# Attention with 32-wide heads: per-pair softmax and transposes, scheduled three pairs ahead

## Chip, cores and metric

One Trainium2 chip, eight cores, one batch element per core, no exchange between cores. The metric is the device time in microseconds of the slowest core.

## What is computed

Four blocks follow each other on a state `x` of 112 rows by 512 (eight batches); the context has 375 rows by 512. Each block is attention and then an MLP of 2048:

```
L0, L3:  keys and values from [context; x] (375 + 112 rows), 16 heads of 32, masked
L1:      two cross attentions on the context, 16 heads of 128 (2048 wide), plus one bias key/value row
L2:      cross attention on the context (375 rows), 16 heads of 32, masked
attn = softmax(q k^T * scale + mask);  out = (attn v) Wo + bo + residual
out  = norm(out);  out = gelu(out W1 + b1) W2 + b2 + residual
```

Everything is float32. Products with the context, the keys, the queries, the attended values and the second MLP weight are computed as three matmuls on a high and a low part.

## The kernel before

The program is one list, `PLAN`, written by `make_plan` (line 86). Each engine walks the same list in order and issues its share of each item; semaphores tie the engines together, and nothing is reordered at run time. SP walks a list of weight units and loads each one (1 MB in two halves) into one of 12 slots when the slot's old owner has been read; `place_units` chooses slots from the list.

A group `g` is 512 columns of heads, in four chunks of 128. Groups 0 (L0), 9 (L2) and 10 (L3) have heads of 32, so a chunk holds four heads, two pairs. Groups 1 to 8 have one head of 128 per chunk and go through `head_attention`, which is not touched. The items of a wide chunk are:

- `scores` (L609, PE): for two heads, six matmuls of 32 rows into the two score banks `S_B`. A head's bank is free when VectorE (DVE) has read the one before it.
- `scores` on DVE (L952): mask and minimum of each head into `prob`, which frees the bank. `exps` on ScalarE (ACT, L802). `norm` on DVE (L960, L964): reciprocal, and one multiply per head.
- `turn` (L628, PE): item `t` transposes key tile `t` of all four heads into one bank, `T_B` for even tiles and `Q_B` for odd ones. It waits for `norm` of all four heads. ACT (L743) copies the bank to `turned[:, t, :]`. L2 has three key tiles, L0 and L3 have four.
- `pv` (L649, PE), `attended` (ACT L744, DVE L884) and `out` (three matmuls, L546 to L548).
- `split` cuts half of a weight unit into its high part on ACT (L743, `wsp`) and its low part on DVE (L883).
- `keys` and `values` (L546 to L548, 12 matmuls) project the context; ACT and DVE take the result out of the banks `KV_B` (keys: L744 and L884).

In `wide_attention` (L109) chunk `c` is transposed while the scores of chunk `c + 1` are made, so one chunk is ahead. `warm_up(T_B, WARM_CHUNK)` (L623) puts four 128x128 matmuls of the identity (eight records in the trace) in front of the first `turn` of chunks 1 to 3 of groups 9 and 10. The plan of `make_plan` puts keys and values between the steps of group 0, and none between those of 9 and 10 except near their ends.

## Time and profile before

| | before |
|---|---|
| median of three runs | 542.59 us (541.26 to 543.85) |
| the profiled execution | 542.57 us |
| its span on the slowest core (core 2) | 540.8 us (all cores 537.5 to 540.8) |
| PE busy (matmul) | 510.5 us, 94% |
| PE weight load busy | 438.0 us |
| DVE busy | 309.7 us, 57% |
| ACT busy | 294.1 us, 54% |
| mean granted TensorE clock, core 2 | 0.984 |

Busy PE time holds pauses inside a group of matmuls and time at the lower clock, so 94% is no measure of useful work. The starts of the timeline's rows tell more than the busy shares: the distance from one group's start to the next is what the group cost.

### The profile page before, as it was taken

The page shows a single profiled execution, that of the slowest core. Times are in us where ns is not written, and L with a number is a line of the kernel's source. Part 1 is how long each engine was busy: PE and PEld are TensorE (multiplying, and loading weights), DVE is VectorE, ACT ScalarE, POOL GpSimd, SP SyncE. Part 2 cuts the span into 40 slices and gives each one's busy share as a digit, 9 for nine tenths or more (in the row PEclk, how much of TensorE's full clock was granted, in tenths as well). Part 3 has the DMA queues.
Part 4 walks back from the last instruction along what each step waited for, and adds up shares of the span by engine and source line. Part 5 has one row for each costly group of instructions (what it writes and reads, how often), then busy time and mean ns, then how long its engine had stood idle before and what let it go on. Part 6 is the DMA issues. An engine that isn't in the chain of part 4 may idle for free.

```text
span 540.8 us, 9198 instructions; the slowest of 8 cores (537.5 to 540.8 us)
## 1 busy us (share of the span) xinstructions
PE 510.5 (94%) x3412; PEld 438.0 (81%) x3412; DVE 309.7 (57%) x681; ACT 294.1 (54%) x634; POOL 14.6 (3%) x33
## 2 busy tenths in 40 slices
PE   6689999999989999999999999999989998999897
PEld 6567788888979999988989899888756887766795
DVE  1474842766474656855665657555566275386373
ACT  2356853655565646745565646465457365376371
POOL 0000000010000000010000000000000100000000
PEclk9799899999999999999999999999999999997999
DMA  8999009994240836573280908599960189930000
GB/s 195 278 303 295 16 0 278 246 299 147 61 174 1 207 105 184 130 220 109 68 243 20 266 28 238 165 265 253 317 200 2 36 212 252 286 107 2 2 1 17
DMA packets 24282, 84.21 MB, mean 156 GB/s; under 512 B 3088, under 2 KB 3968, under 8 KB 24240
## 3 DMA queue, kind: packets, MB, share of 16 engines
q1 hardware_dynamic: 22976, 81.17, 52.6%
q0 software_dynamic: 976, 2.08, 1.2%
q8 instruction: 29, 0.48, 0.4%
q10 hardware_dynamic: 288, 0.37, 0.3%
q14 instruction: 13, 0.11, 0.1%
HBM read 83.37 MB, written 0.23 MB: 155 GB/s over the span
## 4 chain that ended last, share of the span: by engine, by line
PE 64%; issue 16%; DVE 9%; ACT 7%; DMA 2%; SPq 1%; POOL 0%; POOLq 0%
PE bank L546 13%; PE bank L548 13%; PE bank L547 13%; PE bank L684 8%; PE bank L593 5%; PE bank L609 4%; PE bank L628 3%; DVE wsp L883 3%; PE bank L641 3%; DMA raw<-weights 2%; ACT prob L802 2%; ACT wsp L743 2%; DVE prob L964 1%; DVE prob L952 1%; ACT L739 1%
## 5 line engine op out<-in xcount | busy, mean ns | idle before, releaser
L883 DVE TENSOR_TENSOR wsp<-raw,wsp 128x1024 fp32r<-128x1024 f32 x98 | 117.3, 1223 | 35.3 <-ACT wsp L743 34.9
L743 ACT ACTIVATE wsp<-raw 128x1024 fp32r<-128x1024 f32 x98 | 100.2, 1056 | 14.8 <-PE bank L548 12.6
L546 PE MATMUL bank<-ctx,wsp 128*128 128x376 f32 (+1 forms) x176 | 65.9, 374 | 4.3 <-DVE wsp L883 4.3
L547 PE MATMUL bank<-ctx,wsp 128*128 128x376 f32 (+1 forms) x176 | 61.8, 351 | 0.0
L548 PE MATMUL bank<-ctx,wsp 128*128 128x376 f32 (+1 forms) x176 | 61.8, 351 | 0.0
L684 PEld LDWEIGHTS bank<-hT,raw 128*128 128x128 f32 x512 | 58.8, 192 | 2.5 <-issue 1.6
L684 PE MATMUL bank<-hT,raw 128*128 128x112 f32 x512 | 59.1, 275 | 1.2 <-ACT hT L744 1.2
L546 PE MATMUL bank<-wsp,ctx 128*128 128x512 f32 (+3 forms) x140 | 57.0, 407 | 1.0 <-DVE K L884 0.8
L548 PE MATMUL bank<-wsp,ctx 128*128 128x512 f32 (+3 forms) x140 | 55.2, 395 | 0.0
L547 PE MATMUL bank<-wsp,ctx 128*128 128x512 f32 (+3 forms) x140 | 55.0, 393 | 0.0
L743 ACT ACTIVATE V<-bank 128x512 f32<-128x512 f32 (+3 forms) x35 | 21.0, 599 | 58.7 <-PE bank L548 58.7
L609 PE MATMUL bank<-K,Q 32*112 32x488 f32 (+2 forms) x240 | 48.5, 382 | 3.4 <-DVE low L952 2.5
L593 PE MATMUL bank<-hT,raw 128*128 128x112 f32 x352 | 41.5, 276 | 3.5 <-DMA hT<-x_t 2.1
L593 PEld LDWEIGHTS bank<-hT,raw 128*128 128x128 f32 x352 | 40.3, 192 | 4.0 <-DMA hT<-x_t 2.3
L628 PE MATMUL bank<-ident,prob 112*128 112x112 f32 (+3 forms) x272 | 37.5, 267 | 4.8 <-DVE prob L964 4.5
L546 PEld LDWEIGHTS bank<-ctx,wsp 128*128 128x128 f32 x176 | 34.3, 195 | 9.0 <-issue 6.7
L609 PEld LDWEIGHTS bank<-K,Q 32*112 32x112 f32 (+1 forms) x240 | 28.6, 174 | 13.8 <-issue 5.6
L628 PEld LDWEIGHTS bank<-ident,prob 112*128 112x128 f32 (+3 forms) x272 | 29.7, 143 | 12.3 <-issue 4.3
L802 ACT ACTIVATE prob<-prob,low 112x488 f32<-112x488 f32 (+1 forms) x48 | 31.7, 665 | 8.8 <-DVE low L952 8.8
L884 DVE SCALAR_TENSOR_TENSOR K<-bank,vec,K 128x375 fp32r<-128x375 f32 (+2 forms) x44 | 27.5, 625 | 15.7 <-ACT K L744 15.7
L548 PEld LDWEIGHTS bank<-ctx,wsp 128*128 128x128 f32 x176 | 34.3, 195 | 1.3
L547 PEld LDWEIGHTS bank<-ctx,wsp 128*128 128x128 f32 x176 | 34.5, 196 | 1.0
(90 smaller groups left out, 766.3 us busy)
## 6 DMA issues: line engine op xcount, KB each, us to landing
raw<-weights SPq DMA_DIRECT2D x152, 512.0 KB, 9.1
brow<-bias_rows POOLq DMA_DIRECT2D x9, 224.0 KB, 8.6
raw<-ctx_t SPq DMA_DIRECT2D x2, 375.0 KB, 10.3
hT<-x_t ACTq DMA_DIRECT2D x1, 224.0 KB, 8.1
x<-x_rows SPq DMA_DIRECT2D x1, 224.0 KB, 13.2
out<-x SPq DMA_DIRECT2D x1, 224.0 KB, 2.5
mask_i<-mask_int SPq DMA_DIRECT2D x1, 164.1 KB, 13.0
vec<-vectors ACTq DMA_DIRECT2D x1, 138.0 KB, 9.3
```

What stands on the lines that cost most here:

```text
L546: pe.matmul(out, lhs(HI), rhs(HI), start=start, stop=False)
L547: pe.matmul(out, lhs(HI), rhs(LO), start=False, stop=False)
L548: return pe.matmul(out, lhs(LO), rhs(HI), start=False, stop=stop)
L593: last = pe.matmul(half_bank((T_B, Q_B), c), w[:, k, c * P:(c + 1) * P], hT[:, k, :], start=k == H_ORDER[0], stop=k == H_ORDER[-1])
L609: last = pe.matmul(S_B[S_USERS.index(user) % 2][0:LQ, 0:L.cols], Q[r, a, c * LQ:(c + 1) * LQ], K[r, slot, b, 0:L.cols], start=(a, b) == (H ...
L628: last = pe.transpose(b[0:m, n * LQ:(n + 1) * LQ], prob[0:LQ, score_row(g, SCORE[g, c] + j), t0:t0 + m], ident[0:LQ, 0:LQ])
L641: last = pe.matmul(PV_B[:, 0:LQ], V[0:m, g % 2, t, c * P:(c + 1) * P], PT[0:m, CHUNK[g, c] % 2, t * LQ:(t + 1) * LQ], start=t == 0, stop=t ...
L684: last = pe.matmul(b[:, c * LQ:(c + 1) * LQ], w[:, k, c * P:(c + 1) * P], hT[:, k, :], start=k == H_ORDER[0], stop=k == H_ORDER[-1])
L743: return act.activation(dst, src, ACT.Copy, scale=scale)
L802: act.activation(row, src, ACT.Exp, bias=low[0:LQ, n % 8:n % 8 + 1], scale=-1.0, accum_out=den[0:LQ, n % 8:n % 8 + 1]).then_inc(s_exp, 1)
L883: return dve.tensor_tensor(dst, src, hi.bitcast(F32), ALU.subtract)
L884: return dve.scalar_tensor_tensor(dst, src, bias, hi.bitcast(F32), ALU.add, ALU.subtract)
```

## The change

`wide_attention` becomes a loop over the eight pairs of a group. Pair `n` is transposed, pair `n + 1` is normalised, the scores of pair `n + 3` are made and pair `n + 2` goes through the exponential. A new `enter_wide` makes the first three pairs' scores, with fillers between. `turn` now takes a pair: all key tiles of its first head into `T_B`, of its second into `Q_B`, each head with a wait for its own `norm`, and ACT copies each head to `turned[:, j, :]`. `pv` runs once per chunk, after both pairs. The matmuls of the identity ahead of the turns go, and those at the start of the program go from 14 to 11. `Q_B` gets a memset of its own, and PE waits for it. Keys, values and splits are spread anew; in group 10, `keys` 1 now comes behind the scores of the first pair, and in group 0 the second half of the first value unit is split behind the second pair's exponential. Query, mask and out code stay.

The diff, cut (bookkeeping of counts and the unchanged calls are left out):

```diff
-    def wide_attention(g, keys=(), splits=(), filler=(), between=()):
-        last = len(OF[g].tiles) - 1
-        for c in range(GC - 1):
-            put(("turn", g, c, 0), ("turn", g, c, 1), ("scores", g, c + 1, 0))
-            if c > 0:
-                put(("attended", g, c - 1))
-            put(*[("turn", g, c, t) for t in range(2, last + 1)])
-            put(("exps", g, c + 1, 0), ("scores", g, c + 1, 1), ("exps", g, c + 1, 1), ("norm", g, c + 1, 0), ("norm", g, c + 1, 1))
...
+    def enter_wide(g, *fillers):
+
+        put(*pair("scores", g, 0), *pair("exps", g, 0), *fillers[0])
+        put(*pair("scores", g, 1), *pair("exps", g, 1), *fillers[1])
+        put(("other queries", g), *pair("norm", g, 0), *fillers[2])
+        put(*pair("scores", g, 2), *fillers[3])
+
+    def wide_attention(g, fillers, between=()):
+
+        for n in range(2 * GC):
+            c = n // 2
+            put(*pair("turn", g, n), *pair("norm", g, n + 1), *pair("scores", g, n + 3), *pair("exps", g, n + 2), *fillers[n])
+            if n % 2 == 1:
+                if c > 0:
+                    put(("out", g, c - 1))
+                put(("pv", g, c), ("attended", g, c))
+        put(*between, ("out", g, GC - 1))
...
-    split(("v", 0))
-    first = first_scores(0)
-    put(*first[:2], ("keys", 0, 2), *first[2:], ("keys", 0, 3), ("resid", 0), ("values", 0, 0), ("values", 0, 1))
-    split(("k", 1))
-    put(("values", 0, 2), ("values", 0, 3))
-    wide_attention(0, [(1, c) for c in range(GC)], [both(("o", 0)), both(("v", 1))], [("values", 1, 0)], [("values", 1, 1)])
+    v_0, k_1, o_0, v_1 = both(("v", 0)), both(("k", 1)), both(("o", 0)), both(("v", 1))
+    enter_wide(0, [v_0[0], ("keys", 0, 2)], [v_0[1]], [("values", 0, 0)], [("values", 0, 1), ("resid", 0)])
+    wide_attention(0, [[("values", 0, 2), k_1[0]], [k_1[1], ("values", 0, 3)], [o_0[0], ("keys", 0, 3)], [o_0[1], ("keys", 1, 0)],
+                       [v_1[0], ("keys", 1, 1)], [v_1[1], ("keys", 1, 2)], [("keys", 1, 3)], [("values", 1, 0)]], [("values", 1, 1)])
...
-    boundary(4, [("values", 9, 1)], [("query", 9), *first_scores(9), ("values", 9, 2)])
-
-    wide_attention(9, (), [[], both(("v", 10))[:1], both(("v", 10))[1:]], (), [("values", 10, 0)])
+    boundary(4, [("values", 9, 1)], [("query", 9)])
+    v_10, o_10 = both(("v", 10)), both(("o", 10))
+    enter_wide(9, [], [], [("values", 9, 2)], [])
+    wide_attention(9, [[], [], [v_10[0]], [], [v_10[1]], [], [], []], [("values", 10, 0)])
...
-    boundary(6, [], [("x_split", 1), ("query", 10), ("keys", 10, 0), ("keys", 10, 1)])
-    first = first_scores(10)
-    put(*first[:2], ("keys", 10, 2), *first[2:], ("keys", 10, 3), ("values", 10, 3))
-    wide_attention(10, (), [both(("o", 10))])
+    boundary(6, [], [("x_split", 1), ("query", 10), ("keys", 10, 0)])
+    enter_wide(10, [("keys", 10, 1)], [], [("keys", 10, 2)], [])
+    wide_attention(10, [[("values", 10, 3)], [o_10[0], ("keys", 10, 3)], [], [o_10[1]], [], [], [], []])
...
-WARM = {("start", 0): 14, ("norm", 7): 12, **{("norm", i): 4 for i in (0, 1, 2, 3, 4)}, **{("h", i): 3 for i in range(8)}}
-WARM_CHUNK = 4
+WARM = {("start", 0): 11, ("norm", 7): 12, **{("norm", i): 4 for i in (0, 1, 2, 3, 4)}, **{("h", i): 3 for i in range(8)}}
...
-                if t == 0 and c > 0 and OF[g].name != "L0":
-                    warm_up(T_B, WARM_CHUNK)
-                pe.wait_ge(s_prob, SCORE[g, c] + L.nh)
...
+                for n, j in enumerate(heads_of(item)):
+                    bank_free(tq_free, (T_USERS, Q_USERS)[n], item, 1, n)
+                    pe.wait_ge(s_prob, SCORE[g, c] + j + 1)
+                    for t, (t0, m) in enumerate(L.tiles):
+                        last = pe.transpose((T_B, Q_B)[n][0:m, t * LQ:(t + 1) * LQ], prob[0:LQ, score_row(g, SCORE[g, c] + j), t0:t0 + m], ident[0:LQ, 0:LQ])
+                    last.then_inc(t_mm, 1)
...
+                    pe.wait_ge(*turn_done(("turn", g, c, 1)))
+                    for t, (_, m) in enumerate(L.tiles):
+                        pe.wait_ge(*values_done(g, t))
...
-            pe.wait_ge(mask_clear, 1)
+            pe.wait_ge(mask_clear, 2)
...
-                hi_of(turned[0:m, t, :], (T_B, Q_B)[t % 2][0:m, 0:4 * LQ]).then_inc(t_out, 1)
+                        w = len(OF[g].tiles) * LQ
+                        hi_of(turned[:, j, 0:w], (T_B, Q_B)[n][:, 0:w]).then_inc(t_out, 1)
...
             dve.memset(T_B[:], 0.0).then_inc(mask_clear, 1)
+            dve.memset(Q_B[:], 0.0).then_inc(mask_clear, 1)
```

## Rows read from the trace of the kernel before

**Rows 1.** Waits of PE by releaser: us in total, times, longest us.

```profile
PE bank L628 <- DVE prob L964: 4.5, 7, 1.2
```

**Rows 2.** Timeline of PE, layer L2: start us, duration us, what, idle before.

```profile
389.39 0.77 PE L609 MATMUL bank<-K,Q 32*112 32x376 f32 x6
...
402.43 0.99 PE L628 MATMUL bank<-ident,prob 112*128 112x112 f32 x8 [0.98 <-DVE prob L964]
403.35 0.77 PE L609 MATMUL bank<-K,Q 32*112 32x376 f32 x6
...
406.81 0.79 PE L649 MATMUL bank<-turned,V 128*32 128x112 f32 x24
407.53 1.16 PE L553 MATMUL bank<-ident 128*128 128x128 f32 x8
...
415.15 0.99 PE L628 MATMUL bank<-ident,prob 112*128 112x112 f32 x8
...
419.00 0.50 PE L546 MATMUL bank<-wsp,ctx 128*128 128x512 f32 x1
```

**Rows 3.** Timeline of DVE, layer L2.

```profile
391.92 0.55 DVE L952 CUSTOM_DVE_ANT_0 prob<-bank,mask_b 112x375 f32<-112x375 f32 x1 [0.69 <-PE bank L609]
...
392.39 0.54 DVE L952 CUSTOM_DVE_ANT_0 prob<-bank,mask_b 112x375 f32<-112x375 f32 x1
...
394.18 0.16 DVE L960 RECIPROCAL rden<-den 112x2 f32<-112x2 f32 x1
...
395.03 0.16 DVE L960 RECIPROCAL rden<-den 112x2 f32<-112x2 f32 x1
...
408.74 1.23 DVE L883 TENSOR_TENSOR wsp<-raw,wsp 128x1024 fp32r<-128x1024 f32 x1
...
422.79 0.69 DVE L987 TENSOR_TENSOR x<-bank,xb 112x512 f32<-112x512 f32 x1 [2.93 <-PE bank L548]
```

**Rows 4.** Timeline of PE, ACT and DVE, layer L3, core 2.

```profile
461.67 0.47 PE L546 MATMUL bank<-ctx,wsp 128*128 128x488 f32 x1
464.60 0.67 ACT L744 ACTIVATE K<-bank,vec 128x488 fp32r<-128x488 f32 x1 [2.06 <-PE bank L548]
465.30 0.72 DVE L884 SCALAR_TENSOR_TENSOR K<-bank,vec,K 128x488 fp32r<-128x488 f32 x1 [4.23 <-ACT K L744]
481.17 0.67 DVE L952 CUSTOM_DVE_ANT_0 prob<-bank,mask_i 112x488 f32<-112x488 f32 x1 [0.79 <-PE bank L609]
...
482.35 0.16 DVE L960 RECIPROCAL rden<-den 112x2 f32<-112x2 f32 x1
...
483.39 0.17 DVE L960 RECIPROCAL rden<-den 112x2 f32<-112x2 f32 x1
...
507.03 0.69 DVE L987 TENSOR_TENSOR prob<-bank,xb 112x512 f32<-112x512 f32 x1 [1.11 <-PE bank L548]
```

**Rows 5.** The same end of layer L3 on core 7.

```profile
505.21 0.69 DVE L987 TENSOR_TENSOR prob<-bank,xb 112x512 f32<-112x512 f32 x1 [1.09 <-PE bank L548]
```

**Rows 6.** Windows, core 2: busy PE, PEld, DVE, ACT, POOL; clock; DMA share; GB/s.

```profile
407.00:410.00 3.00, 2.89 (x44) 2.39 (x38) 2.87 (x6) 2.28 (x7) 0.00 (x0) 1.00 0.01 3
...
486.00:489.00 3.00, 3.00 (x18) 2.23 (x14) 2.13 (x6) 2.02 (x6) 0.00 (x0) 0.58 0.00 0
```

**Rows 7.** Timeline of PE and DVE, layer L0, and one window of core 2.

```profile
31.62 1.41 PE L609 MATMUL bank<-K,Q 32*112 32x488 f32 x6 [1.07 <-DVE low L952]
...
39.42 0.50 PE L546 MATMUL bank<-wsp,ctx 128*128 128x512 f32 x1 [0.77 <-DVE K L884]
...
60.00:64.00 4.00, 4.00 (x15) 3.90 (x15) 3.93 (x11) 3.43 (x8) 0.00 (x0) 0.59 0.00 0
...
85.76 0.69 DVE L987 TENSOR_TENSOR prob<-bank,xb 112x512 f32<-112x512 f32 x1 [2.93 <-PE bank L548]
```

**Rows 8.** The page's costliest groups: busy us, mean ns of one; idle before.

```profile
L743 ACT ACTIVATE wsp<-raw 128x1024 fp32r<-128x1024 f32 x98 | 100.2, 1056 | 14.8 <-PE bank L548 12.6
...
L802 ACT ACTIVATE prob<-prob,low 112x488 f32<-112x488 f32 (+1 forms) x48 | 31.7, 665 | 8.8 <-DVE low L952 8.8
```

More of the change, by code:

```diff
@@ L107, in split, with pair @@
         put(*[("split", unit, i) for i in pieces])
-    def wide_attention(g, keys=(), splits=(), filler=(), between=()):
-        last = len(OF[g].tiles) - 1
-        for c in range(GC - 1):
-            put(("turn", g, c, 0), ("turn", g, c, 1), ("scores", g, c + 1, 0))
-            if c > 0:
-                put(("attended", g, c - 1))
-            put(*[("turn", g, c, t) for t in range(2, last + 1)])
-            put(("exps", g, c + 1, 0), ("scores", g, c + 1, 1), ("exps", g, c + 1, 1), ("norm", g, c + 1, 0), ("norm", g, c + 1, 1))
-            if c < len(splits):
-                put(*splits[c])
-            if keys:
-                put(("keys", *keys[c]))
-            if c > 0:
-                put(("out", g, c - 1))
-            put(*[("pv", g, c, t) for t in range(last + 1)])
-        c = GC - 1
-        put(("attended", g, c - 1), ("turn", g, c, 0), ("turn", g, c, 1), *filler)
-        if keys:
-            put(("keys", *keys[c]))
-        put(("out", g, c - 1), ("turn", g, c, 2))
-        for t in range(last + 1):
-            put(("pv", g, c, t))
-            if t == 0 and last == 3:
-                put(("turn", g, c, 3))
-        put(("attended", g, c), *between, ("out", g, c))
+    def pair(kind, g, n):
+        return [(kind, g, n // 2, n % 2)] if 0 <= n < 2 * GC else []
+    def enter_wide(g, *fillers):
[12 more added lines that the diff above has]
+        put(*between, ("out", g, GC - 1))
     def head_attention(g, unit_ahead, between=(), keys_ahead=0, values_ahead=0):
@@ L190, in first_scores @@
     def first_scores(g):
-        if OF[g].nh == 1:
-            return [("scores", g, 0), ("other queries", g), ("exps", g, 0), ("norm", g, 0)]
-        return [(kind, g, 0, part) for part in (0, 1) for kind in ("scores", "exps")] + [("other queries", g), ("norm", g, 0, 0), ("norm", g, 0, 1)]
+        return [("scores", g, 0), ("other queries", g), ("exps", g, 0), ("norm", g, 0)]
     put(("warm", "start", 0), ("load", ("q", 0)))
@@ L460, in s_free, with turn_done @@
             return (s_exp if OF[g].kind == "bias" else s_low), SCORE[g, c] + j + 1
[L462 to L463 removed]
+        def turn_done(item, half=None):
+            return t_out, TURNED[item] + (len(heads_of(item)) if half is None else half + 1)
         def tq_free(item, half):
[L467 removed]
+            return (q_out, GC * NTH[item] + 2 * (half + 1)) if item[0] == "query" else turn_done(item, half)
         def half_bank(banks, c):
@@ L612, in scores, with turn, pv @@
                             last.then_inc(s_mm, 1)
[L614 removed]
+            def turn(item, g, c, part=None):
                 L = OF[g]
[L617 to L631 removed]
+                for n, j in enumerate(heads_of(item)):
[4 more added lines that the diff above has]
+                    last.then_inc(t_mm, 1)
+            def pv(item, g, c):
                 L = OF[g]
                 done = NTH["attended", g, c]
[L634 removed]
+                if done > 0:
                     pe.wait_ge(o_split, done)
```

52 lines of the change are left out of this document (18 added, 34 removed).

## The prediction

> **What bounds the kernel now.** I read the waits of PE first. Through most of the program PE runs one large matmul behind another, and the only repeated wait that the change touches is that of the transposes for the normalised probabilities: seven times, 4.5 us in all [rows 1]. That is small, so I went to the timeline of PE in the layers with heads of 32, since waits that lie under filler don't show there. In L2 a chunk of four heads takes 6.36 us: two chunks lie between the transposes at 402.43 and those at 415.15 [rows 2]. Its useful work is eight transposes in 0.92 us (402.43 to 403.35, so about 0.69 for the six of a new pair), twice the scores of a pair at 0.77, the last four transposes, `pv` at 0.72 (406.81 to 407.53) and `out`, for which I take 0.9 (an estimate, a little above `pv`, since its three matmuls are wide ones). With 12 transposes at 1.38 that is 1.38 + 1.54 + 0.72 + 0.9 = 4.5 us. The other 1.8 us are the identity matmuls (1.16) and waiting, and even behind them PE stood idle for 0.98 us until `norm` [rows 2]. So a chunk is bound by a chain that goes round once per chunk: transposes, scores, minimum, exponential, multiply, and back. No engine is full. The same holds in L3. In L0, keys and values fill PE.
>
> The profiled execution took 542.57 us, its span was 540.8, so 1.8 lie around the span; the median of the runs is 542.59. I sum against 542.6.
>
> **L2 (group 9).** The stage runs from 389.39 to the add at 422.79: 33.4 us [rows 2, 3]. The change lets pair n + 3 go through the scores while pair n is transposed, so the chain has three pairs to hide in, and what is late next is the engine with the most work. PE has 4.5 a chunk. DVE has, per pair, two minima at 0.47 (391.92 to 392.39) and a `norm` at 0.85 (394.18 to 395.03, from behind one that did not wait) [rows 3]; I use 0.92, since some will wait for ACT. That is 1.86 a pair, 3.7 a chunk, and with a part of the splits and of `attended` 4.6. So PE and DVE are about even, and DVE sets the last `norm`, because the list gives it minimum and `norm` in turn.
> The entry doesn't change: two score banks exist before and after, and the second pair's minimum starts at 391.92, behind the first. From 392.86, when that pair is done, DVE's list holds three query chunks (392.86 to 394.18, the stretch up to the first reciprocal, 1.32), eight `norm` at 0.92 = 7.4, six minima pairs at 0.94 = 5.6, two split halves at 1.2 = 2.4 [rows 3] and three `attended` at 0.33 (the next smaller vector operation, estimated at half of a 375-wide one and rounded up) = 1.0: 17.7. I add 1.0 for places where it waits: each split half waits for ACT's half (1.06 [rows 8]) behind an exponential, and the last `norm` stands behind an `attended` that PE and ACT must reach first. The last `norm` ends at 392.86 + 18.7 = 411.6. Behind it are six transposes 0.7, `out` 0.9, `pv` 0.8, and `values` with the last `out` up to the add 3.8 (419.00 to 422.79): 417.8. Before, the transposes of the last chunk started at 415.15 and the add at 422.79, 7.6 later [rows 2, 3]. The gain is 422.8 - 417.8 = 5.0 us. Bounds: 5.8 with `norm` at 0.85 throughout and no waits; 2.0 if each pair keeps 0.75 us of chain.
>
> **L3 (group 10).** It runs from 461.67 to 507.03, 45.4 us [rows 4]. The new order puts the first pair's scores right behind `keys` 0. Keys leave the bank through ACT (0.67 at 464.60) and DVE (0.72 at 465.30) [rows 4], so PE now idles from about 464.4 to 466.05, 1.65 us; behind that wait are queued `keys` 1 and all else of PE. Before, `keys` 1 filled it. Then follow on PE scores 0.9 (0.77 for 376 columns, more for 488), `keys` 2.7 (461.67 to ACT's start at 464.60, less the way there), scores 0.9, `keys` 2.7, to 473.2. DVE meanwhile does the query chunks and the first `norm`, done at 474.8, and the second split of the keys, at 475.5. From there it has six minima pairs at 1.18 (481.17 to 482.35) = 7.1, seven `norm` at 1.04 (482.35 to 483.39) = 7.3, one more pair of keys 0.7, two split halves 2.4 and three `attended` 1.0 [rows 3, 4]: 18.5. Going through the list in order, it waits about 2.0 for scores that stand behind `values` 3 on PE, 1.1 and 0.5 for ACT's split halves, and 0.9 ahead of the last `norm`: 4.5. Last `norm` 498.5; then transposes 0.9, `out` 0.9, `pv` 0.9, `attended` 0.7, `out` 0.9: 502.8. That is 4.2 less than 507.0.
> This does not all belong to the change. Core 2 ran part of this stage at the lower clock (0.58 granted over 486 to 489 [rows 6]), and a core that did not was done at 505.21, from a start within 0.1 us [rows 5]: a fall costs 1.8. The identity matmuls are gone, so I grant the new stage one fall on the slowest core too: 4.2 - 1.8 = 2.4. Bounds: 4.5 without a fall and with faster `norm`, 0 with two falls.
>
> **L0 (group 0).** Its end is at 85.76 [rows 7]. PE is full there, so time comes only from its pauses. Those that go: 1.07 and 0.77 us at the entry [rows 7] and, in three later chunks, about 0.5 each in which the second pair's scores wait for a bank (1.41 for six matmuls at 31.62 against 0.9): 3.3. One that comes: `values` 0 needs both halves of its weight, and the second half stands on ACT behind the second pair's exponential. That waits for the third `keys` to be split (0.72), the minimum (0.6 for a head), two exponentials (1.33), the split on ACT (1.06) and on DVE (1.2) [rows 3, 4, 8]. From the third keys' end this is 5.6 us, in which PE has scores (0.9) and half of `values` (1.4): 3.3 us idle, and behind it queue the third pair's scores, `values` 1 and the first transposes. Another 0.7 comes where `keys` 3 is followed by the scores that use it after one turn only. Sum: -3.3 + 4.0 = 0.7 slower, less about 0.7 at the tail, where the last `norm` is done earlier. I take 0, from -2 to +2: the clock decides (0.59 granted over 60 to 64 [rows 7], some 1.7 us lost), as the new pause may bring that fall forward.
>
> **What costs nothing.** The copies out of the transposes stay four a chunk in L0 and L3; in L2 they become four of 336 columns for three of 448, on ACT, which has 2.4 of exponentials in a chunk of over 4 us. The identity matmuls (1.16 in a chunk) lay in a wait; taking them out is worth nothing by itself, and without that cover PE just idles. The memset of `Q_B` and fewer matmuls at the start lie ahead of a load that PE waits for anyway. Loads: in both stages the DMA engines are idle (0.01 and 0.00 [rows 6]), so what the next stage reads first has landed and a shorter stage does not run into a transfer. The per-head waits only let a transposition start earlier.
>
> **Sum.** 5.0 + 2.4 + 0 = 7.4: 542.6 - 7.4 = 535.2.
>
> **Rivals.** (a) No falls: L2 5.5, L3 4.5, L0 1.5, so 531.1. For it: the long pauses of about 1 us go. Against it: many short ones stay.
> (b) The chain stays. Two score banks and lists in order allow three pairs ahead only on paper: if a minimum stands behind a `norm` that waits for an exponential, the wait moves from PE to DVE. Then L2 gives 2, L3 0 and L0 costs 1: 541.6, no change that can be told. Against it: DVE's own work nearly fills the walk above.
> (c) Slower: the clock stays low. Core 2's 0.58 in L3 came behind a pause with identity matmuls still there. If without them L2 and L3 run at 1.2 GHz, PE needs 9.0 for a chunk that took 6.36. Each microsecond at that level loses about half of one, so the gain of 7.4 is used up after some 15 us of it beyond today's; with 24 us of the 34 in the middle of both stages, the time is 542.6 - 7.4 + 12 = 547.2. For it: falls already happen here. Against it: useful work becomes denser, 4.5 in about 4.8 us.
> The Trainium skill, page "TensorE: Matmul & The Clock Gate", section "A second HAM failure mode: psum-queue depth-cycling", says that short PE pauses between groups of matmuls, as banks are cycled, make the clock go down and up and cost throughput. By that rule (c) gains weight; the trace agrees in that the 0.58 follows pauses, but L2 on core 2 ran its chunks at 1.00 (407 to 410 [rows 6]).
>
> **How the numbers follow.** The forecast has 0.58, (a) 0.17, (b) 0.16, (c) 0.09. The range reaches from (a) with its bounds, 530, to (b), 541.5; it leaves out (c) and the ends. A measurement tells 0.5%, 2.7 us, from no change. The forecast and (a) are faster, 0.75, with a quarter of (b), which may end at 539: 0.79. The rest of (b) is the same, 0.12, and (c) is slower, 0.09.
>
> **What would show it.** In L2 the transposes should come every 2.2 to 2.5 us, six at a time, DVE should be busy for over 80% between 395 and 411, and the add should come 28.4 us after the first scores. In L3 a pause of 1.6 us should stand ahead of the first scores. In L0 a pause of 3 us should stand inside `values` 0, released by the low part of a split, and the add should be within 2 us of 85.76. I would be wrong if the granted clock in L2 and L3 fell below 0.8 over a whole stage, or if DVE idled for over a third of L2.

## The result, and the profile after

| | before | after |
|---|---|---|
| median | 542.59 us | 537.91 us (536.74 to 539.99, 8 runs) |
| ratio to the kernel before, 95% interval | | 0.9918 (0.9902 to 0.9935) |
| the profiled execution | 542.57 us | 539.09 us |
| its span on the slowest core | 540.8 us (core 2) | 537.3 us (core 3) |
| L0, first keys to `add`: eight cores | 65.3 to 68.1 us | 64.3 to 69.2 us |
| L2, first scores to `add`: eight cores | 33.4 on four, 33.7 to 36.3 on four | 28.5 on two, 30.0 to 30.1 on six |
| L3, first keys to `add`: eight cores | 43.4 on three, 44.5 to 45.4 on five | 43.0 on all |

The change is 0.8% faster, about 4.4 us where 7.4 were forecast. The stretches between these three stages are the same to 0.1 us (303.65 and 38.88 us on core 3), so the whole difference lies in the stages and in the start. On the slowest cores, core 2 before and core 3 after, it goes like this: the first keys start 1.1 us later (17.67 and 18.78; over the cores after, they start at 15.96 to 18.78), L0 is 1.1 longer, L2 is 3.3 shorter, L3 2.3 shorter. That is 3.4 of the 3.5 us between the spans. As means over the eight cores L0 is 0.9 longer, L2 4.5 and L3 1.5 shorter; the first keys start at 17.6 before and 17.5 after.

The page of the changed kernel, slowest core, and that core's line of the list of cores (span, mean granted clock):

```profile
span 537.3 us, 9073 instructions; the slowest of 8 cores (530.2 to 537.3 us)
...
PE 505.7 (94%) x3358; PEld 434.3 (81%) x3358; DVE 309.8 (58%) x682; ACT 293.3 (55%) x638; POOL 14.5 (3%) x33
...
PEclk8877999999999999999999999999989999899999
```

```profile
core 3: 537.3 us, clock 0.971
```

The cores now differ by 7 us where they differed by 3.3. The row of the clock says where: the third and fourth slice (27 to 54 us) lie in L0.

The waits of PE on core 3 (us in total, times, longest), which answer to [rows 1]:

```profile
PE bank L540 <- DVE wsp L869: 6.6, 4, 2.5
PE bank L615 <- DVE prob L950: 2.8, 7, 0.7
```

The waits of the transposes for the normalised probabilities fell from 4.5 to 2.8 us. The longest item is now a first matmul that waits for the low part of a split weight; 3.8 of its 6.6 us are the two waits around the first `values` in L0, shown below, and 2.5 the wait ahead of L0's first keys.

L2 on core 3, timelines of PE, and of DVE for the last line. They answer to [rows 2] and [rows 3]:

```profile
391.62 0.77 PE L603 MATMUL bank<-K,Q 32*112 32x376 f32 x6
393.13 1.14 PE L603 MATMUL bank<-K,Q 32*112 32x376 f32 x6 [0.74 <-DVE low L938]
394.20 0.77 PE L540 MATMUL bank<-wsp,ctx 128*119 128x512 f32 x1
...
399.44 0.81 PE L615 MATMUL bank<-ident,prob 112*128 112x112 f32 x6
...
403.81 0.81 PE L615 MATMUL bank<-ident,prob 112*128 112x112 f32 x6
...
409.20 0.81 PE L615 MATMUL bank<-ident,prob 112*128 112x112 f32 x6 [0.34 <-DVE prob L950]
...
414.57 0.81 PE L615 MATMUL bank<-ident,prob 112*128 112x112 f32 x6 [0.36 <-DVE prob L950]
415.78 0.81 PE L615 MATMUL bank<-ident,prob 112*128 112x112 f32 x6 [0.40 <-DVE prob L950]
...
421.71 0.69 DVE L973 TENSOR_TENSOR x<-bank,xb 112x512 f32<-112x512 f32 x1 [2.93 <-PE bank L542]
```

Transposes come six at a time. From 403.81 over 409.20 to 414.57 a chunk takes 5.4 us, where one took 6.36 [rows 2]; it is shorter at the start of the stage (399.44 to 403.81, 4.4 us), where the scores of three pairs lie ahead. In front of the second pair's scores PE waits 0.74 us, and the matmuls of `values` behind it start to take 0.77 us instead of 0.5: they run at half clock. The kernel before has the same pause with the same work behind it, here on its core 2:

```profile
390.90 1.14 PE L609 MATMUL bank<-K,Q 32*112 32x376 f32 x6 [0.74 <-DVE low L952]
391.97 0.50 PE L546 MATMUL bank<-wsp,ctx 128*119 128x512 f32 x1
```

That core kept the full clock. Two cores of eight fell at this place before, six after, so the pause alone doesn't decide it. One of the two (core 6) lost only 0.3 us by it, 33.7 for 33.4, since the time came out of the wait for the `norm` behind it; after the change the fall costs its full 1.55.

The three stages as windows (length, busy PE, PEld, DVE, ACT, POOL; granted clock; DMA share; GB/s): core 3, then L2 of core 0 and L0 of core 2, which kept the full clock there:

```profile
18.78:87.97 69.19, 64.55 (x421) 49.28 (x422) 38.59 (x98) 37.80 (x83) 1.22 (x2) 0.88 0.57 184
391.62:421.71 30.09, 27.47 (x230) 19.24 (x230) 19.16 (x69) 20.52 (x58) 0.00 (x0) 0.94 0.27 98
460.59:503.61 43.02, 38.16 (x317) 27.18 (x316) 25.32 (x73) 27.15 (x63) 0.00 (x0) 0.96 0.23 86
```

```profile
391.07:419.61 28.54, 25.93 (x230) 18.12 (x230) 19.16 (x68) 20.54 (x58) 0.00 (x0) 1.00 0.37 119
```

```profile
17.32:81.65 64.33, 58.26 (x421) 44.76 (x422) 38.60 (x99) 37.95 (x83) 1.22 (x2) 1.00 0.59 201
```

At a granted clock of 1.00, L2 takes 28.54 us and L0 64.33. One stretch at half clock (1.2 GHz) in L2 costs 1.55 us. In L0 the two slowest cores, 0 and 3, lose 4.9 us in this way; on both a first stretch begins around the stage's first keys, which wait for their weight (2.50 us on core 3), and the second around the first `values`.

L0 on core 3, timeline of PE, and a window of the same core; L3 on core 3, timeline of PE:

```profile
31.88 0.47 PE L540 MATMUL bank<-wsp,ctx 128*128 128x512 f32 x1 [1.42 <-DVE wsp L869]
...
36.72 0.79 PE L540 MATMUL bank<-wsp,ctx 128*128 128x512 f32 x1 [2.42 <-DVE wsp L869]
...
62.87 0.92 PE L603 MATMUL bank<-K,Q 32*112 32x488 f32 x6 [0.80 <-issue]
```

```profile
38.00:46.00 8.00, 8.00 (x22) 5.35 (x22) 3.71 (x11) 0.60 (x1) 0.00 (x0) 0.50 0.89 357
```

```profile
465.04 0.92 PE L603 MATMUL bank<-K,Q 32*112 32x488 f32 x6 [1.57 <-issue]
465.89 0.78 PE L540 MATMUL bank<-ctx,wsp 128*128 128x488 f32 x1
```

The two pauses of L0 lie around the first `values`, and on core 3 half clock begins behind the first of them (0.47 us for a matmul at 31.88, 0.79 at 36.72). On core 2 the same two, 1.44 and 3.22 us, drew none. In L3 the pause in front of the first scores is 1.57 us ("issue": the profile names no releaser for it), and the keys behind it run at half clock.

### The profile page after: what moved, and what is told of

It reads as the page before. It is cut to its first block, busy times and chain, and to the rows that moved or that the text cites. A ratio compares the mean times of both kernels' runs of the same rounds, so it can differ in the third digit from the quotient of the medians.

```text
span 537.3 us, 9073 instructions; the slowest of 8 cores (530.2 to 537.3 us)
## 1 busy us (share of the span) xinstructions
PE 505.7 (94%) x3358; PEld 434.3 (81%) x3358; DVE 309.8 (58%) x682; ACT 293.3 (55%) x638; POOL 14.5 (3%) x33
## 4 chain that ended last, share of the span: by engine, by line
PE 68%; issue 16%; ACT 7%; DVE 6%; DMA 2%; SPq 0%; POOL 0%; POOLq 0%; DVEq 0%
PE bank L540 15%; PE bank L542 14%; PE bank L541 14%; PE bank L669 8%; PE bank L587 5%; PE bank L603 5%; PE bank L615 3%; PE bank L628 3%; DVE wsp L869 3%; DMA raw<-weights 2%; ACT wsp L728 2%; ACT prob L787 2%; PE bank L636 1%; ACT L724 1%; DVE K L870 0%
## 5 line engine op out<-in xcount | busy, mean ns | idle before, releaser
L869 DVE TENSOR_TENSOR wsp<-raw,wsp 128x1024 fp32r<-128x1024 f32 x98 | 117.8, 1224 | 45.4 <-ACT wsp L728 45.2
L540 PE MATMUL bank<-wsp,ctx 128*128 128x512 f32 (+3 forms) x140 | 60.0, 428 | 4.1 <-DVE wsp L869 4.1
L669 PEld LDWEIGHTS bank<-hT,raw 128*128 128x128 f32 x512 | 58.8, 192 | 2.5 <-issue 1.6
L669 PE MATMUL bank<-hT,raw 128*128 128x112 f32 x512 | 59.1, 275 | 1.2 <-ACT hT L729 1.2
L542 PE MATMUL bank<-wsp,ctx 128*128 128x512 f32 (+3 forms) x140 | 57.4, 410 | 0.0
L541 PE MATMUL bank<-wsp,ctx 128*128 128x512 f32 (+3 forms) x140 | 57.3, 409 | 0.0
L603 PE MATMUL bank<-K,Q 32*112 32x488 f32 (+2 forms) x240 | 46.7, 381 | 4.0 <-issue 2.4
L587 PE MATMUL bank<-hT,raw 128*128 128x112 f32 x352 | 44.2, 286 | 3.6 <-DMA hT<-x_t 2.5
L587 PEld LDWEIGHTS bank<-hT,raw 128*128 128x128 f32 x352 | 42.9, 202 | 4.2 <-DMA hT<-x_t 2.7
L615 PE MATMUL bank<-ident,prob 112*128 112x112 f32 (+3 forms) x272 | 36.4, 263 | 3.8 <-DVE prob L950 2.8
L540 PEld LDWEIGHTS bank<-ctx,wsp 128*128 128x128 f32 x176 | 33.9, 193 | 6.5 <-issue 5.3
L540 PEld LDWEIGHTS bank<-wsp,ctx 128*128 128x128 f32 (+3 forms) x140 | 27.2, 194 | 13.4 <-issue 4.1
L542 PEld LDWEIGHTS bank<-ctx,wsp 128*128 128x128 f32 x176 | 34.0, 193 | 1.3
```

Of the source, the lines that this page charges most:

```text
L540: pe.matmul(out, lhs(HI), rhs(HI), start=start, stop=False)
L541: pe.matmul(out, lhs(HI), rhs(LO), start=False, stop=False)
L542: return pe.matmul(out, lhs(LO), rhs(HI), start=False, stop=stop)
L587: last = pe.matmul(half_bank((T_B, Q_B), c), w[:, k, c * P:(c + 1) * P], hT[:, k, :], start=k == H_ORDER[0], stop=k == H_ORDER[-1])
L603: last = pe.matmul(S_B[S_USERS.index(user) % 2][0:LQ, 0:L.cols], Q[r, a, c * LQ:(c + 1) * LQ], K[r, slot, b, 0:L.cols], start=(a, b) == (H ...
L615: last = pe.transpose((T_B, Q_B)[n][0:m, t * LQ:(t + 1) * LQ], prob[0:LQ, score_row(g, SCORE[g, c] + j), t0:t0 + m], ident[0:LQ, 0:LQ])
```

## The experiments

In each table or text below, a stage at full clock is one whose window shows a granted clock of 1.00. Line numbers are one off in some of these files; the kernel without identity matmuls has those of the kernel before. Ratios are to the kernel before. Each kernel's stages are read from one execution. The runs were on three chips: the first four below on one; that with L3's pause filled, the first with two pairs ahead and the two on identity matmuls on a second; the other three on a third.

### Is the pause in front of L3's first scores on the path?

```diff
-    boundary(6, [], [("x_split", 1), ("query", 10), ("keys", 10, 0)])
-    enter_wide(10, [("keys", 10, 1)], [], [("keys", 10, 2)], [])
-    wide_attention(10, [[("values", 10, 3)], [o_10[0], ("keys", 10, 3)], [], [o_10[1]], [], [], [], []])
+    boundary(6, [], [("x_split", 1), ("query", 10), ("keys", 10, 0), ("keys", 10, 1)])
+    enter_wide(10, [("keys", 10, 2)], [], [("keys", 10, 3)], [])
+    wide_attention(10, [[("values", 10, 3)], [o_10[0]], [], [o_10[1]], [], [], [], []])
```

> The changed kernel with one thing moved: in L3 each of keys 1 to 3 comes one place earlier, so that keys 1 stands ahead of the first scores, as in the kernel before. Changed kernel: 1.57 us of pause behind keys 0, then about 3.4 us at half clock on every core, and the stage (first keys to the add) takes 43.0 us on all eight cores. Theory, the pause and the fall behind it are on the path: the stage falls by 1.6 (pause alone) to 3.3 us (pause and fall), to 41.4 to 39.7, and the ratio to the kernel before goes from 0.992 to about 0.987. Rival, DVE's list sets the end of L3: the pause moves to the waits of the transposes for the multiplied probabilities, the stage stays at 42.3 or more and the ratio at 0.990 or more.

Measured: ratio 0.9961 (0.9941 to 0.9981), slower than the changed kernel. The window of L3 on core 0 and one line of its PE, and windows over three stretches of L3 on core 4:

```profile
457.61:499.05 41.44, 36.46 (x317) 26.04 (x316) 25.14 (x74) 26.81 (x63) 0.00 (x0) 1.00 0.29 97
```

```profile
483.86 0.96 PE L615 MATMUL bank<-ident,prob 112*128 112x112 f32 x8 [1.70 <-DVE prob L950]
```

```profile
474.00:484.00 10.00, 9.31 (x40) 5.99 (x41) 4.57 (x15) 3.96 (x10) 0.00 (x0) 0.66 0.24 86
484.00:488.00 4.00, 2.71 (x46) 1.90 (x46) 3.03 (x8) 4.00 (x11) 0.00 (x0) 1.00 0.00 0
488.00:496.00 8.00, 7.61 (x57) 5.39 (x57) 6.11 (x18) 4.79 (x11) 0.00 (x0) 0.57 0.01 3
```

Without the pause, L3 takes 41.44 at full clock. Other runs below, with the pause in place and the clock full, take 41.44 and 41.45 too. So the pause itself costs nothing: the first part of the theory fell. The rival's mechanism is there: the transposes, whose longest wait for the probabilities is 0.72 us in a run with the keys unmoved (the L2 fill below, core 0), now wait 1.70 once. Half clock still fell on seven cores, and not at the entry: on six of them it begins 26 to 29 us behind the first keys, at that longer wait or right behind it, and on core 4 twice, 16 and 30 us behind them. The stage took 43.0 to 43.85 us on six cores, 47.03 on core 4, where the changed kernel has 43.0 with its one stretch at the entry.

### What made L0 longer?

```diff
-    enter_wide(0, [v_0[0], ("keys", 0, 2)], [v_0[1]], [("values", 0, 0)], [("values", 0, 1), ("resid", 0)])
-    wide_attention(0, [[("values", 0, 2), k_1[0]], [k_1[1], ("values", 0, 3)], [o_0[0], ("keys", 0, 3)], [o_0[1], ("keys", 1, 0)],
+    enter_wide(0, [v_0[0], ("keys", 0, 2)], [v_0[1], ("keys", 0, 3)], [("values", 0, 0)], [("values", 0, 1), ("resid", 0)])
+    wide_attention(0, [[("values", 0, 2), k_1[0]], [k_1[1], ("values", 0, 3)], [o_0[0]], [o_0[1], ("keys", 1, 0)],
```

> The changed kernel with one thing moved: in L0 the fourth keys come ahead of the first values instead of three pairs later, so that PE has 2.7 us of work while the second half of the value weight is split. Changed kernel, slowest core: pauses of 1.42 and 2.42 us around the first half of the first values, the clock at half from 32.4 to 45.9, stage from the first keys to the add 69.2 us (64.3 to 69.2 over the cores; before 65.3 to 68.1). Theory, this pause and the fall behind it are what L0 lost: both pauses together shrink to about 1.2 us, the stage is 65.0 to 66.5 on every core whose clock holds, ratio 0.986 to 0.988. Rival, PE only lacks this filler later (the transposes of the third chunk then wait) and the stage is 67 or more: ratio 0.990 or more.

Measured: ratio 0.9855 (0.9840 to 0.9869), 534.34 us. L0 is 61.2 to 64.6 us. Core 7, one line of PE's timeline and the window over L0:

```profile
34.71 0.50 PE L540 MATMUL bank<-wsp,ctx 128*128 128x512 f32 x1 [2.03 <-DVE wsp L869]
```

```profile
17.52:78.70 61.18, 58.55 (x421) 44.86 (x422) 37.95 (x98) 37.65 (x83) 1.22 (x2) 1.00 0.66 205
```

With the fourth keys in the gap, the pause of 1.4 us ahead of `values` is gone, and so is the 0.80 where the scores of the fourth keys came too soon; the pause inside `values` is 2.03. At full clock this is 61.2 for 64.33, and the slowest core has 64.6 for 69.2. So the pauses were on the path, 3.1 us at full clock; the slowest core gains 1.5 more as it has less half clock. The theory held in its direction and nearly in its ratio, but the pauses shrank less than it said (2.03 for 1.2) and the stage more (61.2 to 64.6 for 65.0 to 66.5).

### Does the pause in L2's entry bring the half clock?

```diff
-    enter_wide(9, [], [], [("values", 9, 2)], [])
+    enter_wide(9, [("warm", "enter", 9)], [], [("values", 9, 2)], [])
-WARM = {("start", 0): 11, ("norm", 7): 12, **{("norm", i): 4 for i in (0, 1, 2, 3, 4)}, **{("h", i): 3 for i in range(8)}}
+WARM = {("start", 0): 11, ("norm", 7): 12, ("enter", 9): 3, **{("norm", i): 4 for i in (0, 1, 2, 3, 4)}, **{("h", i): 3 for i in range(8)}}
```

> The changed kernel with three identity matmuls (six records, some 0.7 us) between the scores of the first and the second pair of L2, where PE pauses 0.74 us for a score bank. Changed kernel: 6 of 8 cores fall to half clock right behind this pause and take 30.1 us from the first scores to the add, the two others 28.5. Theory, the pause brings the fall: at least 7 cores take 28.5 to 28.8, the slowest core gains 1.5 us, ratio 0.989. Rival, the fall comes from the thin scores and transposes themselves, not from the pause: 4 cores or more still take 30 us, ratio 0.991 to 0.993.

Measured: ratio 0.9883 (0.9852 to 0.9914). Windows of L2 and L3 on core 0:

```profile
388.14:416.69 28.55, 26.66 (x236) 18.87 (x236) 19.16 (x68) 20.52 (x58) 0.00 (x0) 1.00 0.44 135
455.57:497.02 41.45, 36.61 (x317) 25.98 (x316) 25.30 (x73) 27.14 (x63) 0.00 (x0) 1.00 0.35 103
```

Three identity matmuls in 0.74 us of waiting bring L2 to 28.55 us on six of eight cores; in the changed kernel it was two. Two cores still have 30.0 and 30.1, one short of the theory's seven, but no core falls at the entry: on these two the half clock begins 22.7 and 22.9 us behind the first scores, behind three waits of the loop (0.67, 0.37 and 0.39 us). L3, which was not edited and still has its pause, kept the full clock on five cores, 41.45 us; in the changed kernel it fell on all eight. So a fall in L3 isn't settled by its own pause alone. The time gains little, as L0 still holds the slowest core.

Over all kernels of this document: with this pause unfilled (eight kernels, 64 cores) half clock begins within 4 us of L2's first scores on 37 cores, from none to seven of a kernel's eight; with it filled (five kernels, 40 cores) on none. The pause is needed for the fall at this place and doesn't suffice for it.

### All three at once

> The three changes together. Theory, three separate terms that add: L0 65 to 66.5, L2 28.5, L3 39.7 to 41.4; against the changed kernel some 2.5 + 1.5 + 2.5 = 6.5 us less, ratio 0.980. Rival, one or more of them do nothing by themselves: ratio 0.985 or more.

Measured: ratio 0.9875 (0.9817 to 0.9932), 535.06 us. L0 60.9 to 64.0, L2 28.5 on all eight cores, L3 42.95 on four and 44.5 to 45.5 on the other four. The rival held: this order of L3's keys brings no gain in L3 and costs up to 2.5 us of what L0 and L2 gained.

### The change's order in L3, with its pause filled

The edits of L0 and L2 above, and five identity matmuls in L3:

```diff
+    put(("warm", "enter", 10))
     enter_wide(10, [("keys", 10, 1)], [], [("keys", 10, 2)], [])
-WARM = {("start", 0): 11, ("norm", 7): 12, ("enter", 9): 3, **{("norm", i): 4 for i in (0, 1, 2, 3, 4)}, **{("h", i): 3 for i in range(8)}}
+WARM = {("start", 0): 11, ("norm", 7): 12, ("enter", 9): 3, ("enter", 10): 5, **{("norm", i): 4 for i in (0, 1, 2, 3, 4)}, **{("h", i): 3 for i in range(8)}}
```

> The changed kernel with the fourth keys of L0 moved ahead of its first values, three identity matmuls between the scores of pairs 1 and 2 of L2 and five identity matmuls behind the first keys of L3 (its keys stay where the change has them). Theory (TensorE's pauses bring the half clock, and the list on VectorE sets the end of L3): L0 61 to 64.5 us from its first keys to its add, L2 28.55 on nearly all cores, L3 41.45 since nothing is left that brings the fall; against the kernel before a ratio of about 0.981. Rival (the fall in L3 comes from the steady part behind the pause, not from the pause): L3 stays at 43 to 45 us on most cores and the ratio at 0.986 or above.

Measured: ratio 0.9804 (0.9775 to 0.9833), 531.67 us. L3 is 41.43 to 41.47 on seven cores and 42.96 on core 4. Core 2, timeline of PE at the entries of L2 and L3, and the windows of the three stages:

```profile
382.27 0.94 PE L548 MATMUL bank<-ident 128*128 128x128 f32 x6
383.13 1.09 PE L604 MATMUL bank<-K,Q 32*112 32x376 f32 x6
...
451.72 1.28 PE L548 MATMUL bank<-ident 128*128 128x128 f32 x10
453.45 0.91 PE L604 MATMUL bank<-K,Q 32*112 32x488 f32 x6 [0.45 <-issue]
```

```profile
16.82:77.94 61.12, 58.59 (x421) 44.89 (x422) 37.96 (x99) 37.53 (x83) 1.22 (x2) 1.00 0.66 212
381.57:410.12 28.55, 26.67 (x236) 18.86 (x236) 19.17 (x69) 20.53 (x58) 0.00 (x0) 1.00 0.38 114
449.00:490.45 41.45, 37.70 (x327) 27.22 (x326) 25.33 (x73) 27.15 (x63) 0.00 (x0) 1.00 0.29 93
```

Ratio and L3 came as the theory had them; core 4 alone has a stretch of half clock in each of the three stages (63.9, 30.1 and 43.0 us). A pause of 0.45 us stands where 1.57 stood, and L3's half clock is gone on seven cores of eight. On core 4 it begins 15.3 us behind the first keys, behind another pause; the last section of the experiments comes back to it. The identity matmuls take nothing from L2 and L3, as they lie in a wait. Each taken against the kernel before, it is 1.1% below the changed kernel.

### Is the third pair ahead needed?

```diff
-        put(("other queries", g), *pair("norm", g, 0), *fillers[2])
-        put(*pair("scores", g, 2), *fillers[3])
+        put(("other queries", g), *pair("norm", g, 0), *fillers[2], *fillers[3])
-            put(*pair("turn", g, n), *pair("norm", g, n + 1), *pair("scores", g, n + 3), *pair("exps", g, n + 2), *fillers[n])
+            put(*pair("turn", g, n), *pair("norm", g, n + 1), *pair("scores", g, n + 2), *pair("exps", g, n + 2), *fillers[n])
```

> The changed kernel with its scores two pairs ahead in place of three. Theory (a pair's chain of scores, min, exps, sum, reciprocal and norm is about 4.1 us, two pairs ahead leave it 4.4, and the engines need 2.2 a pair): L2 stays at 28.5 to 30.1 us and L3 at 41.4 to 43, the time within 1.5 us of the changed kernel. Rival (the third pair ahead is what takes the wait away): each pair takes 2.6 us or more, L2 at 31 us or above and the time 3 us or more above the changed kernel.

Measured: ratio 1.0278 (1.0256 to 1.0300), 557.18 us. L2 is 35.1 and L3 48.0 us on all eight cores, L0 71.7 to 74.3. The theory fell and the rival's sizes held. The granted clock of L2 differs between the cores (0.76 to 0.85) and its length doesn't, so it isn't the clock that sets it. Timeline of core 0 in L2 (PE, DVE and ACT):

```profile
406.03 1.52 PE L602 MATMUL bank<-K,Q 32*112 32x376 f32 x6
...
409.52 0.74 DVE L949 TENSOR_SCALAR prob<-prob,rden 112x375 f32<-112x375 f32 x2
...
410.18 0.54 DVE L937 CUSTOM_DVE_ANT_0 prob<-bank,mask_b 112x375 f32<-112x375 f32 x1
...
410.76 0.61 ACT L786 ACTIVATE prob<-prob,low 112x375 f32<-112x375 f32 x1 [1.94 <-DVE low L937]
...
412.57 0.16 DVE L945 RECIPROCAL rden<-den 112x2 f32<-112x2 f32 x1
...
413.33 1.32 PE L614 MATMUL bank<-ident,prob 112*128 112x112 f32 x6 [1.32 <-DVE prob L949]
```

The scores of the pair end at 407.55, but their minimum starts at 410.18, behind the `norm` of the pair before; the exponential follows at 410.76, the reciprocal at 412.57, and between these DVE has only an `attended` of 0.33 us. Written out for DVE, the list is `norm` n + 1, minimum n + 2, `norm` n + 2: each pair's exponential must pass while DVE stands between its minimum and its `norm`. I had counted the chain over two pairs, and not that the list of DVE closes it within one. With three ahead the list is minimum n + 3, `norm` n + 2, minimum n + 4, `norm` n + 3, and another pair's work lies in between.

A second run puts the scores of pair n + 2 in front of the transposes of pair n:

```diff
-            put(*pair("turn", g, n), *pair("norm", g, n + 1), *pair("scores", g, n + 2), *pair("exps", g, n + 2), *fillers[n])
+            put(*pair("scores", g, n + 2), *pair("turn", g, n), *pair("norm", g, n + 1), *pair("exps", g, n + 2), *fillers[n])
```

> The run e6_ahead2 (scores two pairs ahead, L2 at 35.1 us and L3 at 48.0 on all cores) with a pair's scores queued ahead of the transposes of two pairs before, in place of behind them. Theory (what costs in e6_ahead2 is a loop through TensorE's queue: the scores stand behind transposes that wait for the norm, so norm, transposes, scores, min, exps and norm of two pairs make one loop; the depth itself is enough): L2 back to 28.5 to 30.5 us and L3 to 41.4 to 43.5. Rival (two pairs ahead are too few for the chain itself): L2 stays at 33 us or above.

Measured: ratio 1.0001 (0.9987 to 1.0015), 542.34 us. L3 is 42.9 to 43.5 on five cores (44.4 and 45.9 on three), L2 31.1 on core 2 and 33.2 to 34.1 on the others. Core 2, window of L2:

```profile
389.11:420.25 31.14, 27.29 (x230) 18.96 (x230) 19.27 (x69) 20.88 (x58) 0.00 (x0) 0.95 0.38 115
```

Written out, this is the change's own order on DVE (minimum n + 2, `norm` n + 1, minimum n + 3, `norm` n + 2), with the scores behind `out`, `pv` and the fillers of the pair before. So it isn't a test of depth, as I had put it, but of the list: with minimum and `norm` of another pair in between, L3 is back near the changed kernel's 43.0 on five cores. For L2 the rival's bound of 33 us held on seven cores of eight, and the time is that of the kernel before, some 4.5 us above the changed kernel: the order of the list gives back most of what was lost, not all. My words for the loop in its expectation, that it passes through PE's queue, are not borne out: in the rows above the scores are done 2.6 us before their minimum starts. On core 2, L2 stays 1 us longer than the changed kernel at a similar clock (0.95 and 0.94); the other seven fall twice in it. What of this is due to the third pair ahead and what to the scores' place was not taken apart.

### The identity matmuls, taken from the kernel before and given to the one after

```diff
-WARM_CHUNK = 4
+WARM_CHUNK = 0
```

> The kernel before without its identity matmuls ahead of each head's transposes, and nothing else changed. Theory (they lie in the wait for the norm): L2 stays at 33.4 us on cores without half clock and L3 at 43.4, and the time within 2 us of the kernel before. Rival (they hold the clock up): half-clock stretches in L2 and L3 on all cores, each 1.5 us or more longer, the time 3 us or more above the kernel before.

Measured: ratio 1.0049 (1.0035 to 1.0063), 545.46 us. L2 34.7 to 36.4 us, L3 45.9 to 46.1, with half clock on all eight cores in both. Core 0, one line of PE's timeline and two windows in L2:

```profile
400.42 1.73 PE L628 MATMUL bank<-ident,prob 112*128 112x112 f32 x8 [2.16 <-DVE prob L964]
```

```profile
400.00:405.00 5.00, 4.58 (x22) 3.67 (x24) 1.54 (x6) 1.86 (x5) 0.00 (x0) 0.50 0.16 61
405.00:410.00 5.00, 4.91 (x41) 3.28 (x37) 3.97 (x11) 3.73 (x11) 0.00 (x0) 0.51 0.01 2
```

Without cover the wait for the `norm` is 2.16 us, and half clock holds for the next ten. The rival held in what it says of the clock; its time, 3 us or more, is missed by a little (2.7 us, 0.5%). In the old order the identity matmuls were worth that much.

```diff
                     bank_free(tq_free, (T_USERS, Q_USERS)[n], item, 1, n)
+                    if n == 0 and part == 0 and c > 0 and L.name != "L0":
+                        warm_up(T_B, 4)
```

> The changed kernel with the four identity matmuls back ahead of a chunk's first pair of transposes in L2 and L3 (chunks 1 to 3). Theory (TensorE no longer waits for the norm there, so the identity matmuls are paid where VectorE is not already later): L2 and L3 each 0 to 3.6 us longer, no fewer half-clock stretches, the time 0 to 5 us above the changed kernel. Rival (they hold the clock up): L2 at 28.5 and L3 at 41.4 on most cores, the time 2 us or more below the changed kernel.

Measured: ratio 0.9960 (0.9943 to 0.9976), about 2 us above the changed kernel. Core 3, windows of L2 and L3:

```profile
388.59:419.01 30.42, 28.22 (x254) 20.74 (x254) 19.26 (x68) 20.54 (x58) 0.00 (x0) 1.00 0.40 119
457.90:501.44 43.54, 39.42 (x341) 28.79 (x340) 25.41 (x73) 27.05 (x63) 0.00 (x0) 1.00 0.38 106
```

At full clock L2 is now 30.4 for 28.5 and L3 43.5 for 41.4: 1.9 and 2.1 us, paid. The theory's price held, but not its clause on the clock: L3 kept the full clock on all eight cores, and so takes only 0.5 us more than the changed kernel with its fall (43.0). At the entry of L3 that can't be the matmuls' doing, as they come later: the pause of 1.56 us stands there as before, and no core fell behind it. L2 fell on six cores at its entry, which lies ahead of these matmuls too.

### Two steps further

On top of the version with three fills, the second half of the first value weight is split ahead of the second pair's exponential (first edit); and then six identity matmuls stand for three in L2 (second edit):

```diff
-    enter_wide(0, [v_0[0], ("keys", 0, 2)], [v_0[1], ("keys", 0, 3)], [("values", 0, 0)], [("values", 0, 1), ("resid", 0)])
+    enter_wide(0, [v_0[0], ("keys", 0, 2), v_0[1]], [("keys", 0, 3)], [("values", 0, 0)], [("values", 0, 1), ("resid", 0)])
...
-WARM = {("start", 0): 11, ("norm", 7): 12, ("enter", 9): 3, ("enter", 10): 5, **{("norm", i): 4 for i in (0, 1, 2, 3, 4)}, **{("h", i): 3 for i in range(8)}}
+WARM = {("start", 0): 11, ("norm", 7): 12, ("enter", 9): 6, ("enter", 10): 5, **{("norm", i): 4 for i in (0, 1, 2, 3, 4)}, **{("h", i): 3 for i in range(8)}}
```

> The run e5_fills (fourth keys of L0 ahead of its first values, identity matmuls in L2 and L3) with one step more: in L0 the second half of the first value weights is split ahead of the second pair's scores and exps, so that ScalarE casts it before those exps. Theory (the last pause of L0, 2.04 us at 33.35 us on core 4 of e5_fills in front of the second half of the first values, is the wait for that cast, and it lies on the path and brings the half clock): L0 59 to 61 us on all cores, no half clock in it, the time some 2 to 3 us below e5_fills, a ratio of about 0.976 against the kernel before. Rival (the pause comes back as a later wait for the exps or for VectorE): L0 stays at 61 us and more and the ratio at 0.980.

> The run e9_v_early with six identity matmuls in place of three between the scores of pairs 1 and 2 of L2. Theory (the pause there is 0.74 us and three fill most of it; three more are on the path where no half clock follows): L2 28.6 to 29.2 us on all cores, the time within 1 us of e9_v_early. Rival (three leave the half clock open on some cores, as on core 4 of e5_fills with 30.08 us): the slowest core gains 1.5 us in L2.

Measured: ratios 0.9811 (0.9786 to 0.9836) and 0.9781 (0.9766 to 0.9796), 533.02 and 530.54 us. L0 is 59.8 to 60.1 at full clock, some 1.1 less, and 59.8 to 62.6 over both runs. Core 4 of the first, timeline of PE:

```profile
33.93 0.91 PE L604 MATMUL bank<-K,Q 32*112 32x488 f32 x6 [1.33 <-DVE Q L870]
```

The pause of 2.04 us became one of 1.33: the remaining query chunks now stand on DVE behind the split. So both sides had a part: the path gained 1.1 us at full clock, but the rival's later wait is there, half clock begins behind it on five cores of the first run and three of the second, and the ratio of the first is the rival's. L3 fell again on six cores in each, with nothing edited there. Core 4 of the first again, at the scores of L3's fourth pair:

```profile
461.85 1.41 PE L604 MATMUL bank<-K,Q 32*112 32x488 f32 x6 [0.64 <-DVE low L939]
...
463.57 0.63 PE L542 MATMUL bank<-wsp,ctx 128*112 128x512 f32 x1
```

The matmuls behind this wait for a score bank take 0.63 us instead of 0.39. On all twelve cores, and on core 4 of the run before, half clock begins here, 15 to 16.3 us behind the first keys, and on none at the filled entry. The other cores have the same wait of 0.64 and no fall. So with the entry filled, the next pause is where L3 falls, on some cores. Six identity matmuls give 28.9 us in L2 on all eight cores, where three gave 28.5 on seven and 30.1 on one: L2 is inside the theory's range, and the slowest core gains 1.2 us of the rival's 1.5. The time is 2.5 us less, outside the theory's 1 us, though the two intervals overlap. The intervals of the last version and of the one with three fills overlap; either is about 2% below the kernel before, and over 1% below the changed one.

## Why the prediction came out as it did

- **The time.** 537.9 against 535.2, inside the range of 530.0 to 541.5, faster as forecast, with about 4.4 of the 7.4 us.
- **L2, the mechanism and its size at full clock.** Forecast 28.4 us from the first scores to the `add`; 28.54 on the cores without half clock. DVE is the next limit as said: between 395 and 411 it is busy 13.67 of 16 us, 85%, on core 0 at full clock (78% on core 3, whose `values` ran at half clock there). The eight transposes come every 2.33 us in the mean, 399.44 to 415.78 on core 3, inside the 2.2 to 2.5, but not evenly: 2.7 in the middle of the stage, less at its start. The two runs with two pairs ahead bear out that what counts is how much of other pairs DVE has between a pair's minimum and its `norm`.
- **A sign of being wrong that came true.** DVE idled for 10.9 of 30.1 us of L2 on core 3, 36%, over the third that the prediction set as its limit; at full clock it is 33%, just under a third (19.16 busy of 28.54). This doesn't speak against the walk: by its own terms DVE works 17.7 us and two pairs of minima, 1.9, in a stage of 28.4, which is 31% idle. The limit was set too near the forecast; most of the idle time lies at the two ends of the stage.
- **L2, the step that failed.** The term for half clock was left out without a reason: one fall was granted to L3, none to L2. Its entry has the 0.74 us wait that it had before, and six cores of eight fell behind it, the slowest among them: 30.1, a gain of 3.3 for 5.0. Before, two fell there, and the four cores without any fall gave the 33.4. Filling the pause shows that the fall at the entry needs it (none on 40 cores); why six fell and not two stays open.
- **L3.** Forecast 42.9 with one fall; 43.0 on all eight cores, so 2.3 of the 2.4 came. The walk at full clock was 41.1; 41.45 was measured. The one fall was granted because the identity matmuls go; it came, but at the entry, behind the pause of 1.6 us that stood there as said (1.57), and in other runs with the same pause on eight, seven, five, two or no cores. That it was one is in part luck. That the pause itself is not on the path was in the walk, where DVE ends the stage, and moving the keys showed it.
- **L0, the term that was mis-sized.** Forecast 0, from -2 to +2: the pauses around `values` and at the fourth keys' scores against those that go. Measured 1.1 longer on the slowest core, inside that. At full clock the 0 holds: 64.33 after, and 64.18 on a core of the kernel before without its identity matmuls, which L0 never had. But the terms in it were too small on both sides. The pause inside `values`, forecast as 3.3, is 2.42 on core 3 and 3.22 on cores 0 and 2; that ahead of the fourth keys' scores, forecast as 0.7, is 0.80. One of 1.4 ahead of `values` wasn't forecast. (The waits listed for the first, 0.72 to 1.2, add to 4.9 and not 5.6; ACT's 0.67 for the keys is needed for that.) So 5.5 us of pauses came at full clock, and as the stage grew by only 0.15, more must have gone than the 3.3 reckoned; PE's busy time, which holds short pauses inside a group, is 60.28 on that core of before and 58.26 after. What failed besides is that "the new pause may bring that fall forward" was a remark and not a term: the slowest core lost 4.9 us to half clock where it had lost 3.9, and the stage went from 68.1 to 69.2. With the fourth keys in the gap, 64.6. The `add` came at 87.97, 2.2 us behind 85.76 where within 2 was said; half of that is the later start.
- **The start.** The slowest core's first keys came 1.1 us later than on core 2 before; as the cores differ by 2.8 us there and the means are the same (17.6 and 17.5), I don't put it to the change.
- **"Taking them out is worth nothing by itself".** Wrong for the order of before, where it costs 0.5%; in the order of after, putting them back costs 1.9 and 2.1 us at full clock. They filled a wait that the change takes away.
- **The rivals.** (a) no falls needed its cores at full clock: 531.1 was forecast, and the version with filled pauses that nearly has them takes 531.7, though with L0 some 3 us shorter than the change leaves it. (b) the wait that moves to DVE is what the run with two pairs ahead does, in every pair. (c) half clock over whole stages didn't come with the change (0.94 and 0.96 over L2 and L3), but its mechanism is that of the run of the kernel before without identity matmuls. The rule named beside it, that of the Trainium skill, page "TensorE: Matmul & The Clock Gate", section "A second HAM failure mode: psum-queue depth-cycling", says that short pauses of PE between groups of matmuls let the clock swing. The trace agrees at L2's entry, where 0.74 us of waiting for a score bank is followed by half clock on six cores, and in L3 of the last two runs, where it is 0.64. On two cores of the run with L2's fill it was short waits in the loop (0.37 to 0.67).

## What to carry to other kernels

Write a new order out for each engine, not only for the loop: what decides how far ahead the work must run is how many other instructions lie on one engine between a step and the step that waits for its answer. Price half clock as a term of its own wherever an entry or a moved step leaves a pause ahead of dense matmuls, and look at the slowest core, not at the mean. Dummy matmuls are free in such a pause and are paid in full once the pause is gone, so move them with the wait; and when a pause is filled, look where the next one lies, as half clock may begin there.

## What the runs showed of the hardware

- Half clock followed a pause of 0.74 us in L2's entry on 37 of 64 cores with the same instructions at the same distances, and cost about 1.5 us after the change and 0.3 on one core before it, where a wait behind it took up the loss. With identity matmuls in the pause (three, 0.94 us, in four kernels, or six in one) it began there on none of 40 cores; with three, four cores fell later in the stage, with six none.
- A fall isn't fixed by the stage's own instructions: L3 fell on all eight cores of the changed kernel, on three when only L2 was edited, on none with identity matmuls back in the loop though its entry was the same, on one with both pauses filled and the fourth keys moved in L0, and on six, on another chip, when only the place of a split in L0 differed from that. With the entry filled, it began behind the next wait for a score bank, 0.64 us, on 13 of 24 cores. What sets this from one execution, core or chip to the next stays open.
